# Two-attention transformer block: earlier copies and reciprocals, an earlier layer norm for attention b, three projection banks, a reordered opening

**Trace summary.** The page is one execution under the profiler, slowest core; times in us unless marked ns, Lnnn a source line. Parts: engine busy times, 40 slices in busy tenths (PEclk is TensorE's granted clock), DMA queues, the critical chain, the costliest instruction groups (busy, mean ns, idle before and its releaser), DMA issues. The chain is left out here.

```text
span 2878.9 us, 44940 instructions
## 1 busy us (share of the span) xinstructions
PE 2754.0 (96%) x15401; PEld 2345.9 (81%) x15401; DVE 1881.4 (65%) x3749; ACT 1368.7 (48%) x3341; POOL 804.5 (28%) x725
## 2 busy tenths in 40 slices
PE   6899999999999998999889999999999999999999
PEld 5788788778878887887778888888888888887887
DVE  6777777777777784445666667666666666674442
ACT  4666666666656663333334444444444444443332
POOL 3455666666666651100112101010101020000000
PEclk8999999999999999999989999999999999999999
DMA  5233222322232204100003101110101020002000
GB/s 200 94 118 135 96 96 85 114 88 89 96 110 103 81 19 142 31 1 0 1 8 77 35 23 38 23 38 23 38 15 45 2 58 1 1 12 110 15 15 30
DMA packets 94017, 165.99 MB, mean 58 GB/s; under 512 B 10161, under 2 KB 50657, under 8 KB 93793
## 3 DMA queue, kind: packets, MB, share of 16 engines
q1 hardware_dynamic: 93792, 163.12, 17.9%
HBM read 141.85 MB, written 21.23 MB: 57 GB/s over the span
## 5 line engine op out<-in xcount | busy, mean ns | idle before, releaser
L1559 POOL TENSOR_TENSOR ab_w_lo<-ab_w_raw,ab_w_hi 128x1024 fp32r<-128x1024 f32 x16 | 40.3, 2517 | 920.2 <-ACT ab_w_hi L1554 920.2
L1832 ACT ACTIVATE ab_prob<-psum,ab_ng 128x512 f32<-128x512 f32 x256 | 176.4, 689 | 229.2 <-DVE ab_ng L1925 225.9
L678 POOL TENSOR_SCALAR aa_prob<-aa_prob,aa_ri 128x128 f32<-128x128 f32 (+3 forms) x256 | 152.7, 608 | 230.0 <-DVE aa_ri L1281 230.0
L322 DVE TENSOR_TENSOR ffn_hid<-ffn_gate,psum 128x512 f32<-128x512 f32 x88 | 60.6, 688 | 212.6 <-PE psum L85 208.9
L1065 ACT ACTIVATE aa_prob<-psum,aa_mx 128x128 f32<-128x128 f32 (+3 forms) x256 | 132.3, 523 | 125.3 <-DVE aa_mx L1275 125.1
L1939 DVE TENSOR_TENSOR ab_pt_lo<-psum,ab_pt_hi 128x512 fp32r<-128x512 f32 x256 | 164.4, 683 | 37.4 <-ACT ab_pt_hi L1838 37.2
L85 PE MATMUL psum<-g_xt_hi,aa_xs 128*128 128x512 f32 x512 | 180.4, 413 | 3.7 <-DVE g_xt_lo L1196 2.7
L1922 DVE TENSOR_REDUCE ab_mx<-psum 128x1 f32<-128x512 f32 x256 | 175.7, 687 | 0.3 <-DVE ab_ng L1925 0.3
L1838 ACT ACTIVATE ab_pt_hi<-psum 128x512 fp32r<-128x512 f32 x256 | 139.1, 596 | 64.3 <-PE psum L1712 64.2
L85 PE MATMUL psum<-ab_xt_hi,ab_w_hi 128*128 128x512 f32 x384 | 153.2, 399 | 4.5 <-DVE ab_xt_lo L165 4.5
L85 PE MATMUL psum<-ab_xt_lo,ab_w_hi 128*128 128x512 f32 x384 | 152.7, 398 | 0.0
(11 more groups left out here) (314 smaller groups left out, 9264.7 us busy)
## 6 DMA issues: line engine op xcount, KB each, us to landing
aa_xs<-xt_dram SPq DMA_DIRECT2D x112, 512.0 KB, 4.2
aa_z_raw<-in_w SPq DMA_DIRECT2D x66, 256.0 KB, 3.8
w_dram<-g_w SPq DMA_DIRECT2D x33, 256.0 KB, 2.9
xt_dram<-aa_xs SPq DMA_DIRECT2D x16, 512.0 KB, 3.9
wt_a<-w_dram SPq DMA_DIRECT2D x6, 768.0 KB, 11.8
wt_b<-w_dram SPq DMA_DIRECT2D x6, 768.0 KB, 11.7
aa_stage<-in_Wo SPq DMA_DIRECT2D x16, 256.0 KB, 2.7
ab_w_raw<-in_wq_codes SPq DMA_DIRECT2D x8, 512.0 KB, 3.4
```

The costliest lines, as they stand in the source:

```text
L322: ve.tensor_tensor(hid[:, i % 2, :], gate[:, i % 2, :], x_bank(i, 1), ALU.mult).then_inc(s_hid.sem)
L678: po.tensor_scalar(prob[:, h, 0:wide(n)], prob[:, h, 0:wide(n)], ri[:, h:h + 1], 1.0, ALU.mult, ALU.mult).then_inc(s_norm.sem)
L1832: ac.activation(prob[:, t % 2, :], b_sc[t % 2][:, :], ACT.Exp, bias=ng[:, t:t + 1], scale=SCALE, accum_out=rs[:, t:t + 1]).then_inc(s_exp.sem)
```

**Old kernel.**

- time, median of 3 runs: 2877.34 us
- the profiled execution's own time, and its span: 2881.04 us, 2878.9 us
- TensorE matmuls (PE) busy: 2754.0 us (96%)
- VectorE (DVE), ScalarE (ACT), GpSimd (POOL) busy: 1881.4, 1368.7, 804.5 us
- mean granted TensorE clock (1.0 is full speed): 0.986
- DMA moved: 165.99 MB, 57 GB/s of HBM traffic

**Task.**

```python
# x: (4, 512, 512) float32; each stage adds to x what it makes of layernorm(x)
x = x + attn_a(layernorm(x))   # 16 heads in 4 groups, D = 128: 0.5 * causal softmax attention (rotary q, k)
                               #   + 0.5 * gated linear attention (softmax of q and k, decay from log_sigmoid(k) / 16)
x = x + ffn(layernorm(x))      # w1, w2, w3 made ternary by their mean |w|; sigmoid(x w1') * (x w2'), then w3'
x = x + attn_b(layernorm(x))   # 16 heads, full softmax attention, weights = codes * scales, with biases
x = x + ffn(layernorm(x))      # the same feed-forward again
```

**Patch.** In the feed-forward before attention b, statistics, deviations and inverse deviations of attention b's layer norm are made for batches 1 and 2; `opening` is the object of attention b's weights, which now holds the norm as well.

```diff
@@ -303,6 +304,9 @@
                     if b == B - 1 and m < 4 and not last:
                         opening.high(ac, 0, m)
+                    if b > 1 and m == 2 * TPB + 1 and not last:
+                        ac.preload_act_table_set(TABLE)
+                        opening.norm.deviations(ac, b - 2)
...
@@ -343,6 +347,13 @@
                         if m == 4:
                             opening.columns(ve, b_n)
+                    if b > 1 and not last:
+                        n, t = (b - 2) * TPB, m - TPB - 1
+                        if 0 <= t < TPB:
+                            ve.wait_ge(s_add.sem, s_add.at(b - 1, t))
+                            opening.norm.statistics(ve, n + t, x_tile(g, n + TPB + t))
+                        elif m == FC - 1:
+                            opening.norm.inverse(ve, b - 2)
```

```diff
@@ -401,6 +412,10 @@
             return 0 <= n < S
...
+        def projected(s):
+            return {-3: [0], -2: [1], -1: []}.get(s, [s + 2] if has(s + 2) else [])
...
@@ -427,7 +442,7 @@
         for s in STEPS:
             k, r = part(s)
-            uses += [("q", s + 2)] if has(s + 2) else []
+            uses += [("q", m) for m in projected(s)]
...
@@ -586,9 +601,13 @@
                 for n, (to, name) in enumerate(((cos[:, :, :], "c_cos"), (sin[:, :, :], "c_sin"), (keep[:, :], "c_keep"))):
                     sp.dma_start(to, a[name]).then_inc(s_con[3 + n].sem, 16)
-                for b in range(1, B):
+                def fetch_batch(b):
...
                                  ).then_inc(s_x[TPB + b - 1].sem, 16)
+                fetch_batch(1)
...
@@ -628,6 +647,8 @@
                         sp.wait_ge(norm.s_lo.sem, norm.s_lo.at(tile))
                         sp.dma_start(xt_dram[tile], f32(xs[:, u_turn[u] % RING, :])).then_inc(s_out[tile].sem, 16)
+                    if u in (("q", 0), ("q", 1)):
+                        fetch_batch(2 + u[1])
...
@@ -709,13 +730,15 @@
                     if r == 2:
                         split_gates(k)
-                    if has(s + 2):
-                        rotate(s + 2)
+                    if s == -3:
+                        rotate_keys(k)
+                    for m in projected(s):
+                        rotate(m)
...
                     if has(s + 1):
                         normalise(s + 1, (0, 1))
-                    if r == 2:
+                    if r == 2 and s > -3:
...
@@ -903,8 +926,8 @@
                         if share(s) > 1:
                             turn_past(s, 1)
-                    if has(s + 2):
-                        project_q(s + 2)
+                    for m in projected(s):
+                        project_q(m)
...
@@ -1129,11 +1152,10 @@
                     if r == 3:
                         gate_sums(k)
-                    if s == -2:
-                        norm.deviations(ac, 2)
-                        norm.deviations(ac, 3)
-                    if has(s + 2):
-                        copy_q(s + 2)
+                    if s in (0, 4):
+                        norm.deviations(ac, 2 + s // 4)
+                    for m in projected(s):
+                        copy_q(m)
...
@@ -1163,8 +1185,8 @@
                     if has(s + 1) and r != 3:
                         turn_gated(s + 1)
-                    if has(s + 2):
-                        exp_q(s + 2)
+                    if s == -3 or s > -2 and has(s + 2):
+                        exp_q(max(s + 2, 0))
...
@@ -1177,11 +1199,12 @@
                     if r == 1:
                         copy_kv(k, 1)
+                    if (s, 1) in z_made:
+                        keep_piece(z_made[s, 1])
+                    if r == 1:
...
                     if r == 3:
                         high_keys(k)
-                    if (s, 1) in z_made:
-                        keep_piece(z_made[s, 1])
...
@@ -1330,9 +1353,9 @@
                     ve.tensor_tensor(x, x, b_q[:, :], ALU.add).then_inc(s_add.sem)
...
-                def measure(q):
-                    ve.wait_ge(s_x[TPB + q - 1].sem, 16)
-                    for t in range(q * TPB, q * TPB + TPB):
+                def measure(tiles):
+                    for t in tiles:
+                        ve.wait_ge(s_x[TPB + t // TPB - 1].sem, 16)
...
@@ -1382,13 +1405,13 @@
                     k, r = part(s)
                     tile = s + 7
+                    if has(s):
+                        row_sums(s, (2, 3))
...
                     if has(s + 1):
                         turn_queries(s + 1)
-                    if has(s):
-                        row_sums(s, (2, 3))
...
@@ -1408,8 +1431,8 @@
                     if s == -2:
                         gated_keys(k, range(TPB))
-                    if has(s + 2):
-                        max_q(s + 2)
+                    for m in projected(s):
+                        max_q(m)
...
@@ -1455,12 +1478,8 @@
                     if has(s + 1):
                         maxima(s + 1, (2, 3))
-                    if s == -4:
-                        measure(2)
                     if r == 1:
                         values(k, 1)
-                    if s == -3:
-                        measure(3)
...
@@ -1479,7 +1498,9 @@
                         constants()
                     if s == -5:
-                        measure(1)
+                        measure(range(TPB, 2 * TPB))
+                    if -3 <= s < 4:
+                        measure({-3: (8,), -2: (9, 10), -1: (11,)}.get(s, (12 + s,)))
```

```diff
@@ -1510,6 +1531,8 @@
         self.s_bcol = ph.tally("bcol", [()])
...
+        self.norm = Norm(ph, g.eps, TILES - TPB, xn=self.sc[:, :].rearrange("p (i d) -> p i d", i=2))
...
@@ -1584,11 +1607,12 @@
         pt = ph.both("pt", [P, TPB, TOK])
         o2 = ph.both("o2", [P, PAIR, TOK])
-        b_pj, b_sc, b_t, b_o = g.banks[0:2], g.banks[2:4], g.banks[4:6], g.banks[6:8]
+        b_pj, b_sc, b_t, b_o = g.banks[0:2] + g.banks[7:8], g.banks[2:4], g.banks[4:6], g.banks[6:8]
...
         xn = pair.sc[:, :].rearrange("p (i d) -> p i d", i=2)
-        norm, norm_out = Norm(ph, g.eps, TILES - TPB, xn=xn), Norm(ph, g.eps, TPB, xn=xn, name="out")
+        norm, norm_out = pair.norm, Norm(ph, g.eps, TPB, xn=xn, name="out")
...
@@ -1604,7 +1628,12 @@
                 uses += [("v", p + 1, 0, i) for i in range(2)] if p + 1 < PASSES else []
                 uses += [("o", p, B - 1, t) for t in range(TPB)]
-        turn = {u: i for i, u in enumerate(uses)}
+        first = ("q", STEPS + 2)
+        where, free_at, last = {}, {}, {}
+        for i, u in enumerate(uses):
+            n = i % 2 if i < uses.index(first) else (i - uses.index(first) + 2) % 3
+            where[u], free_at[u], last[n] = n, last.get(n, 0), i + 1
...
@@ -1622,7 +1651,10 @@
         def bank(use):
-            return b_pj[turn[use] % 2]
+            return b_pj[where[use]]
+        def result(s):
+            return b_o[s % 2 if s <= STEPS else 0]
...
@@ -1676,7 +1708,9 @@
                     n = "qk".index(which)
                     w = pair.split(n)
-                    pe.wait_ge(s_pj.sem, max(turn[use] - 1, 0))
+                    pe.wait_ge(s_pj.sem, free_at[use])
+                    if use == first:
+                        pe.wait_ge(s_olo.sem, s_olo.at(STEPS - 1))
...
@@ -1688,7 +1722,7 @@
                     for i in range(2):
                         use = ("v", p, b, i)
-                        pe.wait_ge(s_pj.sem, turn[use] - 1)
+                        pe.wait_ge(s_pj.sem, free_at[use])
...
@@ -1718,12 +1752,12 @@
                     if half == 0:
                         pe.wait_ge(s_pj.sem, s_pj.at("v", p, b, 1))
-                        pe.wait_ge(s_olo.sem, s_olo.at(s - 2))
+                        pe.wait_ge(s_olo.sem, s_olo.at(s - 2 if s < STEPS else s - 1))
...
                     terms = [y for j in range(TPB) for y in products([x[:, j, h * D:(h + 1) * D] for x in v2],
                                                                      [x[:, j, toks] for x in pt])]
-                    ins = matmuls(pe, b_o[s % 2][:, toks], terms)
+                    ins = matmuls(pe, result(s)[:, toks], terms)
...
@@ -1767,6 +1801,8 @@
                     if h == 0 and b > 0 and deferred(s - 1):
                         project_out(p, b - 1)
+                    if ahead:
+                        turn_ahead(s, 0)
...
@@ -1775,21 +1811,19 @@
                         weigh_values(s, 0)
                     if ahead:
-                        turn_ahead(s, 0)
+                        turn_ahead(s, 1)
...
                     turn_probs(s, 3)
                     if ahead:
-                        turn_ahead(s, 1)
+                        turn_ahead(s, 2)
                     if s + 1 < ALL:
                         scores(s + 1, (0, 1))
-                    if ahead:
-                        turn_ahead(s, 2)
                     if late:
                         weigh_values(s, 0)
+                    if ahead:
+                        turn_ahead(s, 3)
                     if not deferred(s):
```

(44 more changed lines are left out.)

**Estimate beforehand.** TensorE was taken to bound every phase the change touches, so only its idle time and lowered clock could be won back. Terms 12 + 2 + 6 + 11 + 4 = 35 us, less 5, gave 30 us: 2847 us, range 2830 to 2865.

**Outcome.** Change in run time: -1.3%.

The changed kernel takes 2837.12 us (median of 4 runs, 2834.06 to 2841.11), against 2876.74 us for the kernel before: a ratio of 0.9866 (95% interval 0.9849 to 0.9883), 39.6 us or 1.3% faster.

The account below looks back on a forecast made before the run.

Parts of the forecast that it names:

- the start of attention b: First steps of attention b: inverse deviations made in the feed-forward remove 11 of 13.8 us of waits; steadier work returns 4.
- the third bank: Third projection bank: wins nothing, since steady steps are busy for 299.24 of 300 us.
- the opening: Opening of attention a: query 0's projection fills gaps and later batches' statistics leave VectorE's list, winning 6 us.
- The two waits meant: Where attention b begins: 9.3 us of waits for the first normalised tile and 4.5 us for the last turned tile.
- The clock's term: Where attention b begins, granted clock 0.83 with 6.2 of 20 us idle: steadier work gives back another 4 us.
- Attention a's steady steps: Attention a: 12 us back from copying the piece earlier and about 2 us from earlier reciprocals.
- the earlier copy of the weight piece: Attention a: copy moved ahead of the gate's logarithm wins back 12 of 14.0 us waited after 11 pieces.
- the earlier reciprocals: Attention a: they shorten the 4.4 us of waits for GpSimd's normalising by about 2 us.
- The danger to the other side: 55 steps from step 9 each wait 1 us, costing 55 us, to 2902 us; slower by over 0.2%: chance 0.05.
- The 5 us kept back for waits that take the place of others: Whole kernel: 5 us taken off the 35 us sum for new waits replacing those removed.

**Why the time came out as it did.**

The kernel became 39.6 us faster, 2876.74 to 2837.12 us, where 2847 us was forecast. The main cause is the first six steps of attention b, which fell from 143.4 to 119.9 us: with their layer norm alone put back they took 143.8 us and the kernel 2860.19 us. That 30 us were forecast and 39.6 came is in part luck: the start of attention b and the third bank gave more than forecast, and the opening cost time in place of winning it.

- **The start of attention b: cause partly wrong, and too small.** The forecast was that making the inverse deviations in the feed-forward takes VectorE's work from ahead of the first tile, for 11 us, and 4 us more from the clock. The two waits meant fell from 13.8 to 3.2 us, so their size was right, but the step that failed is "with the inverse made in the feed-forward, 11 of these 13.8 us go": with the inverses made there but the tiles normalised and turned at their old places, 9.4 of the 13.8 us of waits stayed (4.9 for the first normalised tile, 4.5 for the last turned one) and the six steps took 136.7 us. The early inverses are worth 7 us, the earlier places they allow another 17. The clock's term was too small: over the six steps TensorE's idle time fell from 22.4 to 10.0 us, and the same 656 matmuls kept it busy for 109.9 in place of 121.1 us, at a granted clock of 0.99 in place of 0.90. So 11.2 us came by the clock, where 4 were set down.
- **Attention a's steady steps: total right, terms not separate.** 12 us were set down for the earlier copy of the weight piece and 2 us for the earlier reciprocals. Steps 14 to 63 fell from 796.9 to 783.2 us (786.4 in the profiled execution of the changed kernel). But with the copy put back they took 793.6 us, and with the reciprocals put back 794.8 us: against the kernel before, the copy alone wins 2.1 us, the reciprocals alone 3.3 us, both together 10.5 to 13.7. Executions of kernels with both moves differ by 3.2 us here, so the two small gains may be nothing, while the joint gain is clear of that. Each of the two waits stood hidden behind the other: the wait for GpSimd's normalising, 4.4 us before, grows to 13.4 us when only the copy is moved, and that for the copy is 14.1 us when only the reciprocals are.
- **The opening of attention a: wrong in sign.** 6 us were forecast, as the projection of query 0 fills gaps. With the opening put back in its old order the kernel took 2829.34 us, so the new order costs 8 us or so; step 14 was reached at 275.4 us, against 283.2 to 286.9 in the six kernels with the new order. The projection did fill a gap: from 20 to 40 us TensorE was busy for 15.86 us in place of 13.70. But the filling was taken from the next gap. In the old order TensorE projects query 1 from 43.3 to 47.8 us, while VectorE finishes query 0; in the new order that work was done before, and TensorE stood idle for 6.6 us in one go, with a granted clock of 0.66 from 40 to 60 us in place of 0.83 before. Query 0 itself was ready later too, at 49.3 to 51.4 us in place of 47.2 before and 45.1 with the old order back: four products of the queries on VectorE took 3.73 in place of 1.97 us beside query rotations on GpSimd, and 1.6 us of statistics stood ahead of the low part that TensorE waited for. Four products of the keys that take 1.14 us with GpSimd idle took 3.56 us beside such rotations, but in an execution where they took 1.14 us query 0 came no sooner than that range. The Trainium skill, SBUF — State Buffer, section "Who interferes with whom", states that a VectorE instruction with two SBUF inputs contends with a GpSimd instruction that reads SBUF; the 3.56 against 1.14 us agree. Which of the other causes costs how much was not tried apart.
- **The third projection bank: wrong.** It was forecast to win nothing, as steady steps were busy for 299.24 of 300 us. With two banks again, queries 6 to 63 of attention b took 1067.6 us against 1061.8 us: the bank is worth 5.8 us. An output projection of 24 matmuls takes 5.59 us with three banks and 5.76 us with two, and TensorE counts as busy throughout in both; the 28 such projections of this stretch add up to 157.3 and 162.8 us. The step that failed is reading a busy time of 299.24 of 300 us as no room to win. The Trainium skill, Perfetto Trace Analysis, section "Identifying the Most-Contended Engine", states that matmul busy time is not a good measure of how close a kernel is to its roofline, because pipelined instructions look smaller in the trace. The trace agrees as far as the busy time hides these 0.17 us.
- **The danger to the other side** was that one bank for weighted values makes each step wait 1 us for the previous low part. Such a wait did not appear: from query 9 to 63 the time fell from 1004.6 to 998.7 us.
- **The 5 us kept back for waits that take the place of others** were not all needed: in attention a the wait for the gated queries' low part grew from 2.1 to 4.8 us and that for the queries' low part from 9.8 to 10.6 us. The wait for GpSimd's normalising fell by 1.0 us (4.4 to 3.4) where 2 were forecast. The larger loss came in the opening, where none was set down.

Two things stay open. From step 63 of attention a to query 0 of attention b the changed kernel was 2.2 us faster, but this goes with the clock and not with the code: from 20 to 40 us behind step 63 the granted clock was 0.91 in five executions that took 290.1 to 290.3 us, and 0.83 in three that took 291.8 to 293.4 us, two of which have the changed feed-forward. Why it differs is not known. And with the old opening put back, step 14 was reached 7.5 us sooner than before (275.4 and 282.9 us). 2.1 of these lie ahead of step 0, where the two kernels have the same lists; the other 5.4 lie where only the reciprocals differ. With the new opening, putting the reciprocals back cost 2 to 4 us from step 0 to step 14. How much of the 5.4 is a difference between executions is not shown.

**What to carry to other kernels.**

When a late producer holds TensorE up, making its inputs earlier is worth only a part (7 of 24 us here) until the producer itself is moved earlier in its engine's list, and a wait hidden behind another is worth little until both go: forecast such moves as a pair. A TensorE that shows no idle time can still lose time to the reuse of a PSUM bank, so compare the distance between the starts of the same matmuls, not the busy share. Before work is moved into an idle gap, look at what the other engines then do at the same time, and at the gap that it leaves where it stood. Idle time taken from TensorE is worth more than its length where its granted clock rises with it.

**What the runs showed of the hardware.**

Four 128x128 products with both inputs in SBUF took 1.14 us on VectorE with GpSimd idle, in the old order of the opening and once in the new, and 3.56 us beside GpSimd's rotations. Two projection banks against three cost 0.17 us in 24 matmuls of 128x512 (5.76 against 5.59 us) without a wait or idle time in the trace. A step of 34.4 us in which TensorE was idle for 4.3 us, 2.07 and 1.50 of it at one go, went with a granted clock of 0.90; one of 28.3 us, idle for 1.6 us and at most 0.71 at one go, with 1.00.
